# Sums of weights, quantization and block 0's layer norm moved in an eight-core attention and ternary feed-forward kernel

### What is the reference?

```python
scores = einsum('bqhd,bkhd->bhqk', q, k) / sqrt(64)      # 16 heads, 4 for keys and values
scores = 30.0 * tanh(scores / 30.0)
mask = (j <= i) & (j > i - 1024)
p = softmax(where(mask, scores, -1e30))
x = layernorm(x + (p @ v) @ Wo.T)                        # x: (4, 4096, 1024)

def quantize(W):
    gamma = mean(abs(W))
    return clip(round(W / (gamma + 1e-5)), -1.0, 1.0)
h = relu(x @ quantize(W1).T + b1)                        # W1: (4096, 1024)
x = layernorm(x + h @ quantize(W2).T + b2)               # W2: (1024, 4096)
```

### What does the change do?

- Quantization: GpSimd clips all 64 tiles itself (VectorE clipped the 32 of w2), and its three passes are interleaved: the rounding pass of tile i, the store of tile i-1, the clip of tile i+1, the last pass of tile i.
- The sums of absolute values are planned closer together. The threshold of w1 is due in slot 18 instead of 19, that of w2 in slot 40 instead of 46, and the loads for quantization follow them.
- Block 0: each of the eight output projections is cast to bf16 (into `sq2` instead of `QT`) and squared right after its evacuation, and six of the eight query projections that followed the statistics stand ahead of them. The first feed-forward product starts in slot 32 instead of 34, the second in slot 48 instead of 51, later blocks three or four slots sooner.
- On VectorE only the norm tasks of blocks 1 to 3 run ahead of the evacuations of their slot, and a sum of absolute values no longer runs ahead of the normalization.

```diff
@@ -39,9 +39,14 @@
 NQO = 2
 
 
-def spread(slots, first, per, items):
+def spread(slots, first, per, items, extra=()):
+
+    c, room = first, per
     for n, item in enumerate(items):
-        slots[first + int(n / per)].append(item)
+        while n >= room:
+            c += 1
+            room += per + (1 if c in extra else 0)
+        slots[c].append(item)
 
 
 def f1_items(k):
...
@@ -106,39 +111,45 @@
            ("st1", 3): 5, ("st2", 2): 6, ("st2", 3): 7}
 
 
-COST = {"gamma": 1.25, "cast1": 0.5, "center": 0.8, "rstd1": 3.4, "norm1": 0.8, "scale1": 0.8, "clip": 0.8}
+THR1_AT, THR2_AT = 18, 40
+COST = {"gamma": 1.25, "cast1": 0.5, "center": 0.8, "rstd1": 3.4, "norm1": 0.8, "scale1": 0.8}
 ROOM = (2.6, 3.8, 1.3)
-EARLY = ("norm1",)
+EARLY = [("norm1", k, dc) for k in range(1, NBLK) for dc in range(DCH)]
 
 
 def plan():
     fill = [[] for _ in range(NSLOT)]
     spread(fill, 0, 2, [("v", 1, 1), ("v", 1, 0), k_item(0, 0), ("v", 0, 1), ("v", 0, 0), k_item(2, 1)])
-    spread(fill, 3, 1.63,
+    spread(fill, 3, 1.66,
            [k_item(1, 1), k_item(0, 1)] + q_items(2, 1)
            + [k_item(3, 0)] + v_items(3) + q_items(3, 0) + [k_item(3, 1)]
            + [k_item(4, 0)] + v_items(4) + q_items(4, 0) + [k_item(4, 1)]
            + [k_item(5, 0)] + v_items(5) + q_items(5, 0) + [k_item(5, 1)] + q_items(3, 1))
-    fill[19].append(("gam", 0, 0))
-    spread(fill, 25, 2, wo_items(0) + q_items(4, 1)[:2] + [("st1", 0, 0), ("st1", 0, 1)]
-           + q_items(4, 1)[2:] + q_items(5, 1))
-    spread(fill, 34, 1.85, f1_items(0))
-    fill[46].append(("gam", 1, 0))
+    fill[THR1_AT].append(("gam", 0, 0))
+    held = q_items(4, 1) + q_items(5, 1)
+    fill[24] += held[0:2]
+    for n, slot in enumerate((25, 25, 25, 26, 26, 26, 27, 27)):
+        fill[slot].append(("wo", 0, n))
+    fill[28] += held[2:4]
+    fill[29] += held[4:6] + [("st1", 0, 0), ("st1", 0, 1)]
+    fill[30] += held[6:8]
+    spread(fill, 32, 2, f1_items(0))
+    fill[THR2_AT].append(("gam", 1, 0))
     first = f2_items(0, 0, 1)
     for dc in range(1, 4):
         first += wo_items(1)[3 * dc - 3:3 * dc] + f2_items(0, dc, dc + 1)
     first += f2_items(0, 4, 5) + [("st1", 1, 0), ("st1", 1, 1)] + f2_items(0, 5, 8)
-    spread(fill, 51, 2.25, first)
-    spread(fill, 70, 3.3,
+    spread(fill, 48, 2.1, first, (58, 62))
+    spread(fill, 67, 3.3,
            f1_items(1)[:6] + [("st2", 0, 0), ("st2", 0, 1)] + f1_items(1)[6:]
            + f2_items(1, 0, 1) + wo_items(2) + f2_items(1, 1, 4)
-           + [("st1", 2, 0), ("st1", 2, 1)] + f2_items(1, 4, 8))
+           + [("st1", 2, 0), ("st1", 2, 1)] + f2_items(1, 4, 8), (81, 85))
     late = (f1_items(2)[:6] + [("st2", 1, 0), ("st2", 1, 1)] + f1_items(2)[6:]
             + f2_items(2, 0, 1) + wo_items(3) + f2_items(2, 1, 4)
             + [("st1", 3, 0), ("st1", 3, 1)] + f2_items(2, 4, 8)
             + f1_items(3)[:6] + [("st2", 2, 0), ("st2", 2, 1)] + f1_items(3)[6:]
             + f2_items(3, 0, 8) + [("st2", 3, 0), ("st2", 3, 1)])
-    spread(fill, 93, 4, late)
+    spread(fill, 89, 4, late)
 
     where = {item: c for c in range(NSLOT) for item in fill[c]}
     aux = [[] for _ in range(NSLOT)]
...
@@ -155,14 +166,19 @@
     sqrt_at, square_at = {}, {}
     for k in range(NBLK):
         c = where[("wo", k, DCH - 1)]
-        pack(c, [("cast1", k, dc) for dc in range(DCH)], 4.0)
-        square_at[c + 1] = k
+        if k == 0:
+            for dc in range(DCH):
+                aux[where[("wo", 0, dc)]].append(("cast1", 0, dc))
+                square_at.setdefault(where[("wo", 0, dc)] + 1, []).append((0, dc))
+        else:
+            pack(c, [("cast1", k, dc) for dc in range(DCH)], 4.0)
+            square_at[c + 1] = [(k, dc) for dc in range(DCH)]
         c = where[("st1", k, 1)]
         if k == 0:
             pack(c, [("center", k, dc) for dc in range(DCH)], 4.0)
         sqrt_at[c + 1] = SQRT_OF[("st1", k)]
         pack(c + 1, [("rstd1", k, 0)], 4.0)
-        pack(c + 2, [("norm1", k, dc) for dc in range(DCH)], 2.2)
+        pack(c + 2, [("norm1", k, dc) for dc in range(DCH)], 4.8 if k == 0 else 2.2)
         assert all(("norm1", k, dc) not in aux[n] for dc in range(DCH)
                    for n in range(where[("f1", k, 0)], NSLOT))
         if k == 0:
...
@@ -170,15 +186,13 @@
         c = where[("st2", k, 1)] + (1 if k < 3 else 0)
         sqrt_at[c] = SQRT_OF[("st2", k)]
         aux[c + (1 if k < 3 else 0)].append(("rstd2", k, 0))
-    pack(2, [("gamma", i, 0) for i in range(32)])
-    aux[19].append(("thr", 0, 0))
+    pack(1, [("gamma", i, 0) for i in range(32)])
+    aux[THR1_AT].append(("thr", 0, 0))
     for n, i in enumerate(range(32, NPASS)):
-        pack(20 + n * 4 // 5, [("gamma", i, 0)], 1.3)
-    assert all(("gamma", 31, 0) not in aux[c] for c in range(19, NSLOT))
-    assert all(("gamma", 63, 0) not in aux[c] for c in range(46, NSLOT))
-    aux[46].append(("thr", 1, 0))
-    for n, i in enumerate(range(32, NPASS)):
-        pack(47 + n // 2, [("clip", i, 0)], 0.5)
+        pack(THR1_AT + 1 + n * 2 // 3, [("gamma", i, 0)], 1.3)
+    assert all(("gamma", 31, 0) not in aux[c] for c in range(THR1_AT, NSLOT))
+    assert all(("gamma", 63, 0) not in aux[c] for c in range(THR2_AT, NSLOT))
+    aux[THR2_AT].append(("thr", 1, 0))
     return fill, aux, sqrt_at, square_at
 
 
...
@@ -236,7 +250,7 @@
 TILES, TILE_LAST = tile_table()
 
 
-QUANT_AT = ([20 + n * 5 // 6 for n in range(32)] + [47 + n * 3 // 5 for n in range(32)])
+QUANT_AT = ([THR1_AT + 1 + n * 2 // 3 for n in range(32)] + [THR2_AT + 1 + n * 2 // 3 for n in range(32)])
 
 
 def sync_order():
...
@@ -455,22 +469,30 @@
                 gpsimd.wait_ge(sem["q1red"], 25 + hc)
                 gpsimd.dma_start(wob[hc], woP[hc]).then_inc(sem["wos"], 16)
 
-            def quantize(i):
+            def clip(i):
                 w = i // 32
                 if i % 32 == 0:
                     gpsimd.wait_ge(sem["thr"], w + 1)
+                gpsimd.wait_ge(sem[f"qld{i % 3}"], 16 * (i // 3 + 1))
                 q = qld[i % 3][:, :]
-                if i < 32:
-                    gpsimd.wait_ge(sem[f"qld{i % 3}"], 16 * (i // 3 + 1))
-                    chain(gpsimd.tensor_scalar(q, q, lim[:, w:w + 1], nlim[:, w:w + 1],
-                                               ALU.min, ALU.max))
-                else:
-                    gpsimd.wait_ge(sem["qclip"], i - 31)
-                chain(gpsimd.tensor_scalar(q, q, inv[:, w:w + 1], ROUND, ALU.mult, ALU.add))
+                gpsimd.tensor_scalar(q, q, lim[:, w:w + 1], nlim[:, w:w + 1], ALU.min, ALU.max
+                                     ).then_inc(sem["qa"], 1)
+
+            def to_round(i):
+                w = i // 32
+                gpsimd.wait_ge(sem["qa"], i + 1)
+                q = qld[i % 3][:, :]
+                gpsimd.tensor_scalar(q, q, inv[:, w:w + 1], ROUND, ALU.mult, ALU.add
+                                     ).then_inc(sem["qb"], 1)
+
+            def ternary(i):
+                gpsimd.wait_ge(sem["qb"], i + 1)
                 if i >= NQO:
                     gpsimd.wait_ge(sem[f"qout{i % NQO}"], 16 * (i // NQO))
-                gpsimd.tensor_scalar(qout[i % NQO][:, :], q, -ROUND, 1.0, ALU.add, ALU.mult
+                gpsimd.tensor_scalar(qout[i % NQO][:, :], qld[i % 3][:, :], -ROUND, 1.0, ALU.add, ALU.mult
                                      ).then_inc(sem["q2cmp"], 1)
+
+            def quant_store(i):
                 gpsimd.wait_ge(sem["q2cmp"], i + 1)
                 dst = (w1q if i < 32 else w2q)[(i % 32) // 2][:, (i % 2) * 1024:(i % 2 + 1) * 1024]
                 gpsimd.dma_start(dst, qout[i % NQO][:, :]).then_inc(sem[f"qout{i % NQO}"], 16)
...
@@ -510,8 +532,16 @@
                     gpsimd.tensor_tensor(xk[:, c], xk[:, c], mean2[:, :], ALU.subtract
                                          ).then_inc(sem["xc2"], 1)
 
-            for i in range(NPASS):
-                quantize(i)
+            for w in range(2):
+                clip(32 * w)
+                for i in range(32 * w, 32 * w + 32):
+                    to_round(i)
+                    if i % 32:
+                        quant_store(i - 1)
+                    if i % 32 < 31:
+                        clip(i + 1)
+                    ternary(i)
+                quant_store(32 * w + 31)
             ln1_center(1)
             ln1_scale(1)
             ln2_out(0)
...
@@ -620,7 +650,8 @@
                 out = bank((kind, k, which))
                 for dc in range(DCH):
                     tensor.wait_ge(s, DCH * k + dc + 1)
-                    rhs = QT_r[:, k, dc, :] if which == 0 else sq[:, dc * 512:(dc + 1) * 512]
+                    x = sq2[:, dc * 512:(dc + 1) * 512] if kind == "st1" and k == 0 else QT_r[:, k, dc, :]
+                    rhs = x if which == 0 else sq[:, dc * 512:(dc + 1) * 512]
                     mm = tensor.matmul(out[:, :], ones_bf[:, :], rhs,
                                        start=(dc == 0), stop=(dc == DCH - 1))
```

(34 more changed lines are left out.)

### Where does the old version spend its time?

One profiled execution on the slowest core, in us unless ns is written; L12 is line 12 of the kernel. 1 busy time (PEld: TensorE's weight loads), 2 busy tenths in 40 slices (PEclk: granted clock), 3 DMA queues, 4 the chain that ended last, 5 costly groups with the idle time before them and its releaser, 6 DMA issues.

```text
span 1052.0 us, 14847 instructions; the slowest of 8 cores (1039.3 to 1052.0 us)
## 1 busy us (share of the span) xinstructions
PE 925.2 (88%) x4836; PEld 376.7 (36%) x4836; DVE 537.5 (51%) x599; ACT 623.2 (59%) x488; POOL 379.1 (36%) x356
## 2 busy tenths in 40 slices
PE   4899897888889979969799999899998999899992
PEld 1434333233333323323233333333333444344441
DVE  1277666469886565565933322427424144641225
ACT  0699897898788977867876867767651110012000
POOL 2000013788666466767700250006203404407004
PEclk9999999999999999999899999999998999999997
DMA  9967777995499668776111134211111541223212
GB/s 186 182 193 197 202 158 197 306 298 156 126 265 298 204 169 236 198 194 171 36 50 35 46 121 140 71 41 41 60 50 51 171 169 60 71 64 134 93 41 80
DMA packets 56202, 146.40 MB, mean 139 GB/s; under 512 B 6720, under 2 KB 14912, under 8 KB 54464
## 3 DMA queue, kind: packets, MB, share of 16 engines
q1 hardware_dynamic: 44352, 120.27, 36.9%
q0 software_dynamic: 11776, 25.17, 12.9%
HBM read 139.12 MB, written 18.87 MB: 150 GB/s over the span
## 4 chain that ended last, share of the span: by engine, by line
PE 54%; DVE 14%; DMA 12%; ACT 7%; issue 7%; POOL 5%; DVEq 0%; POOLq 0%; ACTq 0%; SPq 0%
PE gps L649 16%; PE gps L635 13%; PE spsP L694 5%; PE pvO L720 5%; PE pvD L726 4%; PE gps L604 4%; ACT Pst L799 3%; ACT Tst L781 3%; DMA w2q<-qout 3%; DMA qin<-w1P 3%; DVE den_sb L822 2%; DVE den_sb L823 2%; PE spsP L702 2%; DMA wk_bf<-wkP 2%; DVE QT L891 2%
## 5 line engine op out<-in xcount | busy, mean ns | idle before, releaser
L781 ACT ACTIVATE Tst<-spsP 128x1024 f32<-128x1024 f32 x288 | 281.1, 1023 | 106.7 <-PE spsP L694 64.3
L799 ACT ACTIVATE Pst<-Tst,cm 128x3072 bf16<-128x3072 f32 x96 | 274.0, 2854 | 13.2 <-PE pvD L726 0.9
L649 PE MATMUL gps<-hT,ring 128*128 128x512 bf16 x1024 | 233.8, 385 | 19.0 <-DMA ring<-w2q 5.7
L635 PE MATMUL gps<-QT,ring 128*128 128x512 bf16 x1024 | 232.9, 384 | 9.7 <-DVE hT L933 3.6
L649 PEld LDWEIGHTS gps<-hT,ring 128*128 128x128 fp8e4 x1024 | 98.2, 99 | 151.6 <-issue 43.5
L635 PEld LDWEIGHTS gps<-QT,ring 128*128 128x128 fp8e4 x1024 | 97.5, 99 | 140.5 <-issue 33.0
L694 PE MATMUL spsP<-QT,KT 64*128 64x512 bf16 x576 | 104.3, 395 | 43.2 <-ACT Tst L781 40.8
L720 PE MATMUL pvO<-Pst,Vv 128*64 128x512 bf16 x576 | 118.7, 405 | 16.6 <-DVE QT L824 16.3
L933 DVE TENSOR_SCALAR hT<-gps,b_sb 128x512 bf16<-128x512 f32 x76 | 55.6, 744 | 150.5 <-PE gps L635 150.5
L764 ACT ACTIVATE hT<-gps,b_sb 128x512 bf16<-128x512 f32 x52 | 35.6, 685 | 142.9 <-PE gps L635 142.9
L726 PE MATMUL pvD<-Pst,vrep 128*64 128x512 bf16 x576 | 117.2, 399 | 0.0
(11 more groups left out here) (81 smaller groups left out, 810.6 us busy)
## 6 DMA issues: line engine op xcount, KB each, us to landing
qin<-w1P SPq DMA_DIRECT2D x32, 512.0 KB, 5.6
qin<-w2P SPq DMA_DIRECT2D x32, 512.0 KB, 8.8
qld<-w1P SPq DMA_DIRECT2D x32, 512.0 KB, 7.2
ring<-w1q SPq DMA_DIRECT2D x64, 256.0 KB, 2.6
qld<-w2P SPq DMA_DIRECT2D x32, 512.0 KB, 4.8
ring<-w2q SPq DMA_DIRECT2D x64, 256.0 KB, 2.8
ring<-wob SPq DMA_DIRECT2D x32, 256.0 KB, 5.4
xb<-xP POOLq DMA_DIRECT2D x5, 1024.0 KB, 30.0
```

The source lines that it names most:

```text
L635: mm = tensor.matmul(out[:, :], weight(tile, (fc % 2) * 8 + dc), QT_r[:, k, dc, :], start=(dc == 0), stop=(dc == DCH - 1))
L649: mm = tensor.matmul(out[:, :], weight(tile, fc % 16), hT[:, fc * 512:(fc + 1) * 512], start=(fc == 0), stop=(fc == NFC - 1))
L781: scalar.activation(Tst[:, (T % 3) * 1024:(T % 3 + 1) * 1024], spsP[T % 2][:, :], AF.Tanh, scale=1.0 / 240.0).then_inc(sem["tanh"], 1)
L799: scalar.activation(Pst[c % 2][:, :], Tst[:, :], AF.Exp, bias=cm30[:, :], scale=30.0).then_inc(sem["expd"], 1)
```

### How fast was the old version?

| | |
|---|---|
| measured time | 1052.72 us, median of 3 (1052.38 to 1055.6) |
| profiled execution | 1053.58 us, span 1052.0 us on the slowest core (1039.3 to 1052.0 us over the cores) |
| TensorE (PE) busy | 925.2 us, 88% |
| ScalarE (ACT) busy | 623.2 us, 59% |
| VectorE (DVE) busy | 537.5 us, 51% |
| GpSimd (POOL) busy | 379.1 us, 36% |
| last exp of attention | starts at 775.7 us |

### Faster or slower?

The kernel now needs 1.0% less time.

The changed kernel takes 1043.89 us (median of 5, 1040.47 to 1049.22) against 1052.72 us, a ratio of 0.9899 with a 95% interval of 0.9866 to 0.9933. It is 1.0% faster, 8.8 us; 1041 had been predicted. The profiled execution took 1040.47 us (span 1038.9 us on the slowest core, core 6; the profiled core of before is core 1).

What follows compares the result with a forecast made beforehand. The prediction took TensorE, busy 925 of 1052 us, to bound the kernel. Its terms of -11, -3 and +2 us summed to -12 us, for 1041 us, range 1026 to 1056.

Steps and rivals of the forecast that it cites:

- Block 0's second product: Block 0's second feed-forward product, 380 to 520 us: half of TensorE's 21.9 us of pauses comes back, -11 us.
- the lead: Block 0, w2's threshold ahead of the second product: what counts, as the threshold comes six slots sooner, the product only three.
- Skewing does not raise the rate: GpSimd's quantization of w2: interleaved passes gain no speed; three passes and the store take about 4.2 us a tile.
- VectorE freed of 32 clips: VectorE, clips of w2: it sheds 32 clips with 34.0 us of waits for their loads, which stood ahead of its evacuations.
- Block 0's layer norm: Block 0's first layer norm, 220 to 285 us: casts and squares leave the chain and go beside the matmuls, -3 us.
- Denser loads: Loads of w1 and w2 elsewhere: standing denser, they make VectorE wait in its sums, +2 us.
- The way to a slower end: VectorE's sums: late loads would hold normalizations and with them TensorE, for about 1060 us; chance of slower 0.18.
- the same matmuls gain only out of pauses: TensorE, whole kernel: busy 925 of 1052 us, so a new order of its matmuls can gain only from its pauses.

### Why was the prediction right in its number and wrong in half of its terms?

The kernel got 8.8 us faster (1.0%) and 12 us had been forecast, with 1043.89 inside the range. The sum was right by luck: a term of 16 us had the wrong sign, and a gain of 12 us that nobody had forecast, with 6 us more than forecast in a third place, cancelled it. Below, what TensorE "lost" in a stage is the stage's length less its matmul time at full clock: its pauses, and the time that matmuls took longer at the lower clock. It is the median of the eight cores of one profiled execution.

**The main cause: fill moved forward into attention.** With fill from block 0's first feed-forward product on back in its old slots, and all else changed, the kernel took 1066.92 us, 1.1% slower than before instead of 1.0% faster. Some 9 us of that difference come from slots 31 to 33, which that mixture left without fill and the kernel before did not; some 10 us are the stage from block 2's to block 3's first product, which lost 15.4 us before, 3.5 changed and 13.8 with the fill back. The earlier sums alone, without that move, took 1051.62 us, no different from before. Whether the move pays without earlier sums was not tried, and neither was VectorE's new order of tasks by itself.

**Block 0's second product, forecast at -11 us: right in sign and size, by a path that was half wrong.** The forecast was that half of its 21.9 us of pauses would go, since w2's threshold comes six slots sooner and the product three. Between the start of that product and block 1's first one TensorE lost 27.5 us before and 10.6 after, 17 us less. Its pauses fell by 11 us (19.2 to 8.2, median of the cores); the rest came from less time at the lower clock. Slots were not times, though: the threshold came 3 us sooner (354.3 instead of 357.6 us) and the product started 11 us later (398.0 instead of 387.1 us), so the lead grew from 30 to 44 us. A lead alone can do it: with earlier sums alone it was 64 us and the stage lost 16.0 us, with VectorE still clipping and the passes not interleaved. At the 44 us of the changed kernel it did not suffice, as the next two paragraphs show.

**"Skewing does not raise the rate": wrong as a step.** Skewing is the interleaving of two tiles' passes. The forecast added up three passes and a store to about 4.2 us a tile (its terms give 4.14), with no gap between them. Set one behind the other they took 4.94 us a tile of w2, 1.5 us of it outside the passes; interleaved 4.04 us. Without the interleaving the same stage lost 24.3 us, at the same lead of 44 us. In the whole kernel this did not show (1044.02 us), because the two stages ahead lost 9 us less, for a reason that is open.

**VectorE freed of 32 clips: part of the same term.** The forecast named VectorE's 34.0 us of waits for their loads beside the lead. With the clips put back, again at a lead of 44 us, GpSimd took 4.35 us a tile and the stage lost 18.0 instead of 10.6 us; the kernel took 1046.26 us, within the spread. So at one lead the stage lost 10.6, 18.0 and 24.3 us at 4.04, 4.35 and 4.94 us a tile, one profiled execution each: GpSimd's rate counted beside the lead.

**Block 0's layer norm, forecast at -3 us: this is the step that failed.** From the output projection to the first feed-forward product TensorE lost 31.3 us instead of 15.6, 16 us more. The forecast read the chain of waits, found casts and squares in it (3.88 and 2.69 us) and priced their removal. It did not ask what would arrive last once they were gone. (Of eight query projections six stood behind the statistics before and two do now, so four moved ahead of them.) Two things were in the diff: the projections stand three to a slot instead of two, and their weights' loads stand in one queue behind more loads for quantization, each of which waits for GpSimd. On the slowest core TensorE then waited 13.9 us for these weights. Issuing these eight loads earlier, and nothing else, took the stage to 16.3 us and the kernel to 1031.57 us, 12 us faster. Even then the stage was no better than the 15.6 us before, so the 3 us of gain did not come in any case. Putting the casts back together changed nothing that can be measured (1046.77 us).

**Denser loads, forecast at +2 us in VectorE's sums: right place, wrong victim.** VectorE's waits for w2 in its sums did grow from 9.1 to 19.5 us on the slowest core, and the stage from the first to the second feed-forward product lost 1.5 us more. The larger price of the density fell on the load queue: with earlier sums alone, the stage of the output projection already lost 27.2 us instead of 15.6.

**Later blocks, no term at all: 12 us.** The diff starts block 2's fill in slot 89 instead of 93, so that more of it runs between scores. From block 2's to block 3's first product TensorE lost 15.4 us before and 3.5 after. The waits of the kernel before, on its slowest core in 740 to 930 us:

```profile
PE gps L649 <- DVE x2a L940: 3.7, 1, 3.7
PE gps L635 <- DVE hT L933: 3.2, 1, 3.2
PE gps L604 <- DVE x2b_t L926: 1.6, 1, 1.6
```

and of the changed kernel:

```profile
PE gps L680 <- DVE x2a L970: 1.7, 1, 1.7
PE gps L680 <- DVE hT L963: 1.3, 1, 1.3
```

These waits for evacuations, at 905, 793 and 846 us, stood where no attention was left beside the fill: the last exp starts at 775.7 us there, and at 804.8 us in the changed kernel. The forecast limited itself to the stages of block 0; its statement that the same matmuls gain only out of pauses was nearly true (over the span pauses fell by 10 us, and time at the lower clock gave some 4 more) and should have been applied to the whole span.

**The way to a slower end (late loads hold VectorE's normalizations, 1060 us): did not happen.** TensorE's waits for normalizations fell from 16.3 to 6.3 us. Late loads did hold TensorE, but through its own weights.

### What carries over to other kernels?

When a wait is taken out of a chain, ask which event then comes last, and look above all at loads that share an in-order queue with loads that wait for an engine: 12 us hung on the place of eight small loads. When the bound engine only has pauses to give, account for the lost time of every stage between milestones of its program, not only for the stage that the change names. A lead counted in slots has to be turned into us, as slots stretch with the fill that is put into them. In this kernel fill that moved forward was worth more than its place suggests, as it closed pauses of attention slots and of the stage behind attention.

### What did the runs show of the hardware?

The lower level of TensorE's clock was a cost of its own. In the changed kernel's chain of waits (start us, us, what) a pair of matmuls of one line stands with 0.22 and, half a us later, the next with 0.43 us, and 16 matmuls of the output projection took 5.99 us right behind a pause of 6.1 us and 5.88 us behind one of 7.8 us, where later ones took 3.56 us:

```profile
221.74 0.22 PE pvO L751 x2
...
222.28 0.43 PE pvO L751 x2
...
415.91 3.56 PE gps L634 x16
```

Over the kernel before, the lost time is 149 us and the pauses alone 124 us, so some 25 us, 2.4% of the span, went to matmuls at the lower level. In the change, block 0's projection stage got 11.7 us more of pauses and 15.7 us more of lost time. From these rows, an estimate: each of the two pauses cost 2 to 3 us more than itself.

The Trainium skill, "TensorE: Matmul & The Clock Gate", section "What's actually happening", gives the two states as 1.2 and 2.4 GHz. The steps of 0.43 and 0.22 us agree with that ratio.
